# A GNN layer with residual layernorm on one core: POOL resets its DMA state ahead of the drain that closes the block

## The chip, the cores and the metric

The kernel runs on one core of one Trainium2 chip. The metric is the device time of one execution in microseconds; for the kernel before, the median of three timed runs is 774.76 us.

## The reference

One layer of message passing over a graph of 100,000 nodes with 128 features each and 25,000 edges, whose destinations are sorted, then a residual and a layernorm without weights:

```python
edge_input = jnp.concatenate([node_features[src], node_features[dst]], axis=-1)
h = jax.nn.relu(edge_input @ msg_w1 + msg_b1)
message = h @ msg_w2 + msg_b2
messages = jax.ops.segment_sum(message, dst, num_segments=node_features.shape[0])
update_input = jnp.concatenate([node_features, messages], axis=-1)
u = jax.nn.relu(update_input @ upd_w1 + upd_b1)
x = _layernorm(x + (u @ upd_w2 + upd_b2), axis=-1)
```

## The kernel before

The program is one block with a body for each engine. The nodes are cut into 49 groups of 2048 (`GROUPS`), the edges into 49 groups of 512. A loop over the groups treats every node as if it had no incoming edge and stores its row to `out`; for the edges it gathers the rows of sources and destinations, forms the messages, sums them by destination with a scan, computes the update of the destination again, now with its messages, and scatters the 512 rows over those that the nodes' pass stored.

SP issues the plain loads and stores. POOL issues everything that goes through an index: `gather(g)` issues four indirect DMAs into `src_x` (L819) and four into `dst_x` (L824); `scatter_group(g)` issues four from `edge_z` into `out` (L829). The order on POOL is written out by hand: `gather(g)`, and behind it `scatter_group(g - LATE)` with `LATE = 6`, then the last six scatter groups alone. Each of these DMAs increments one of 24 semaphores by 16 when it has landed: `src_gathered`, `dst_gathered` and `scattered`, eight each (`AHEAD = 8`).

Behind the last scatter POOL waits until every scatter has landed (L914 and L915, one wait for each of the eight `scattered` semaphores). Then it waits for `any_far_made` (L917) and reads the flag `any_far` (L918). Here the flag is zero, so a loop that would scatter kept rows is passed over and POOL only increments a counter (L935).

There the body of POOL ends. The block itself then closes: every engine has a drain, and all five meet at a barrier of two semaphores. These instructions carry line 82 in the profile. The other four engines' drains are in front of the same barrier; POOL's drain is the last thing that POOL does ahead of it. A like group of drains opens the program and carries line 946.

Of the kernel before, what the change touches and what calls it, by code (L numbers as in the profile page):

```python
# [33 lines left out]
def gnn_resnorm(nc, x, src, dst, msg_w1, msg_b1, msg_w2, msg_b2, upd_w1, upd_b1, upd_w2, upd_b2, out):  # L34
# [47 lines left out]
    with ExitStack() as ctx:  # L82
# [724 lines left out]
        def _(pool):  # L807
# [126 lines left out]
            with pool.Else():  # L934
                pool.sem_inc(waits_passed, 1)  # L935


_INS = ["x", "src", "dst", "L0_gnn_msg_w1", "L0_gnn_msg_b1", "L0_gnn_msg_w2", "L0_gnn_msg_b2",
        "L0_gnn_upd_w1", "L0_gnn_upd_b1", "L0_gnn_upd_w2", "L0_gnn_upd_b2"]
# [17 lines left out]
```

## Time and profile before

| | |
|---|---|
| three timed runs | 774.76, 774.76, 774.88 us (median 774.76) |
| the profiled execution | 773.89 us |
| its span | 772.2 us |
| mean granted TensorE clock in it | 0.974 of full speed |

The span is the stretch between the first and the last instruction in the trace; 773.89 - 772.2 = 1.7 us of the execution lie around it. Where the text gives the moment of an instruction, it is counted from the span's start. A name such as POOLq stands for the queue of POOL's own sequencer, which handles waits, branches, register moves and drains; POOL alone stands for the work that it hands on, the making of DMA descriptors among it.

### The profile page before, as it was taken

What the parts mean: (1) busy time and instruction counts of PE and PEld (TensorE: products, weight loads), DVE (VectorE), ACT (ScalarE), POOL (GpSimd) and SP (SyncE); (2) the same over time, 40 slices, a digit from 0 to 9 for tenths busy, and PEclk for the clock granted to TensorE, in tenths of its full rate; (3) what the DMA queues carried; (4) which work ended last, traced back from release to release, by engine and by line L of the source; (5) the groups of instructions that cost most, each with busy time, mean ns of one, the idle gap of its engine ahead of it and who ended that gap; (6) DMA issues with size and microseconds to landing.
All of it is one profiled execution on the core that took longest, in us unless ns stands there. A gap on an engine that the chain in (4) does not pass through costs nothing.

```text
span 772.2 us, 14660 instructions
## 1 busy us (share of the span) xinstructions
PE 695.6 (90%) x4440; PEld 581.0 (75%) x4521; DVE 687.9 (89%) x1505; ACT 654.1 (85%) x1429; POOL 575.6 (75%) x599
## 2 busy tenths in 40 slices
PE   2999999999999999999999999989889889899610
PEld 2788888888888888888888888878778778788400
DVE  4799999999999999999999999989889898899520
ACT  1699999999999999999999999989889889899630
POOL 5777777777777777777777777777777777777773
PEclk9999999999999999999999999999999999999865
DMA  5857656666566566566665665665556565533430
GB/s 149 284 174 231 217 177 218 221 204 212 196 225 216 178 221 221 186 212 214 214 217 182 227 219 179 216 208 182 204 185 219 168 229 190 197 112 104 151 106 19
DMA packets 43744, 148.33 MB, mean 192 GB/s; under 512 B 13760, under 2 KB 21650, under 8 KB 31123
## 3 DMA queue, kind: packets, MB, share of 16 engines
q1 hardware_dynamic: 24849, 110.37, 40.2%
q0 software_dynamic: 18816, 37.01, 16.4%
q8 instruction: 37, 0.61, 0.3%
q14 instruction: 42, 0.34, 0.1%
HBM read 84.79 MB, written 64.30 MB: 193 GB/s over the span
## 4 chain that ended last, share of the span: by engine, by line
PE 44%; POOL 23%; issue 10%; DMA 2%; POOLq 1%; DVE 0%; ACT 0%; ACTq 0%
PE out_ps L382 15%; PE turned_ps L342 8%; POOL src_x L819 8%; POOL out L829 8%; POOL dst_x L824 8%; PE pre_ps L350 3%; PE pre_ps L347 3%; PE pre_ps L348 3%; PE edge_ps L401 3%; PE out_ps L369 2%; PE edge_ps L347 2%; PE edge_ps L350 2%; PE edge_ps L348 2%; DMA dst_x<-in_x,dst_t 1%; POOLq L834 1%
## 5 line engine op out<-in xcount | busy, mean ns | idle before, releaser
L512 ACT ACTIVATE node_z<-node_z,shift,scale 128x128 f32<-128x128 f32 x735 | 302.9, 487 | 0.0
L829 POOL DMA_INDIRECT out<-edge_z,out_t x196 | 195.3, 997 | 59.7 <-issue 58.2
L819 POOL DMA_INDIRECT src_x<-in_x,src_t x192 | 187.0, 974 | 58.5 <-issue 54.9
L824 POOL DMA_INDIRECT dst_x<-in_x,dst_t x192 | 183.7, 957 | 58.5 <-issue 57.3
L382 PEld LDWEIGHTS out_ps<-w_out,node_u 128*128 128x128 f32 x1568 | 206.8, 192 | 6.8 <-ACT node_u L494 0.7
L382 PE MATMUL out_ps<-w_out,node_u 128*128 128x128 f32 x1568 | 206.8, 275 | 4.1
L614 DVE BATCH_NORM_STATS2 stats<-node_z 128x6 f32<-128x256 f32 x392 | 149.4, 422 | 1.8
L593 DVE TENSOR_TENSOR node_xT<-turned_ps,node_xT 128x512 fp32r<-128x512 f32 x196 | 134.3, 685 | 11.4 <-ACT node_xT L486 5.3
L609 DVE TENSOR_TENSOR node_z<-out_ps,node_x 128x512 f32<-128x512 f32 x196 | 133.1, 679 | 5.1 <-PE out_ps L382 5.0
L494 ACT ACTIVATE node_u<-pre_ps,b_u 128x512 f32<-128x512 f32 x196 | 133.6, 682 | 3.6 <-PE pre_ps L350 2.7
L486 ACT ACTIVATE node_xT<-turned_ps 128x512 fp32r<-128x512 f32 x196 | 114.8, 586 | 8.0 <-PE turned_ps L342 8.0
L342 PE MATMUL turned_ps<-ident,node_x 128*128 128x128 f32 x784 | 118.1, 274 | 0.0
L347 PE MATMUL pre_ps<-node_xT,upd_parts 128*128 128x512 f32 x196 | 113.9, 581 | 0.0
L342 PEld LDWEIGHTS turned_ps<-ident,node_x 128*128 128x128 f32 x784 | 96.9, 141 | 16.7
L350 PE MATMUL pre_ps<-node_xT,upd_parts 128*128 128x512 f32 x196 | 82.5, 421 | 0.2 <-DVE node_xT L593 0.2
L348 PE MATMUL pre_ps<-node_xT,upd_parts 128*128 128x512 f32 x196 | 77.0, 393 | 0.0
L653 DVE TENSOR_TENSOR_SCAN summed<-same,summed,edge_m 128x512 f32<-128x512 bf16 x48 | 60.8, 1268 | 3.8 <-ACT edge_m L524 3.8
L369 PE MATMUL out_ps<-b_parts,ones 128*128 128x512 bf16 x164 | 62.9, 383 | 0.0
L634 DVE TENSOR_SCALAR edge_z<-edge_z,scale,shift 128x128 f32<-128x128 f32 x196 | 62.0, 388 | 0.0
L500 ACT ACTIVATE edge_u<-edge_pre,b_u 128x512 f32<-128x512 f32 x49 | 35.5, 724 | 30.7 <-DVE edge_pre L661 30.7
L382 PE MATMUL out_ps<-w_out,edge_u 128*128 128x128 f32 x392 | 52.0, 276 | 4.1 <-ACT edge_u L500 4.1
L350 PEld LDWEIGHTS pre_ps<-node_xT,upd_parts 128*128 128x128 f32 x196 | 36.8, 188 | 23.2 <-DVE node_xT L593 16.8
(95 smaller groups left out, 961.4 us busy)
## 6 DMA issues: line engine op xcount, KB each, us to landing
node_x<-in_x SPq DMA_DIRECT2D x49, 1024.0 KB, 5.3
out<-node_z SPq DMA_DIRECT2D x48, 1024.0 KB, 4.1
same<-goes_on SPq DMA_DIRECT2D x49, 128.0 KB
out<-edge_z,out_t POOLq DMA_INDIRECT x196
src_x<-in_x,src_t POOLq DMA_INDIRECT x192
dst_x<-in_x,dst_t POOLq DMA_INDIRECT x192
out<-node_z SPq DMA_DIRECT2D x1, 832.0 KB
w_upd<-in_L_gnn_upd_w SPq DMA_DIRECT2D x1, 128.0 KB, 4.9
```

The source lines that it names most:

```text
L342: c = pe.transpose(turned_ps[:, bank, j * P:(j + 1) * P], rows[:, q, first + j, :], ident[:, :])
L347: pe.matmul(to, weight[LOW], xT[:, HIGH, :], start=start, stop=False)
L350: return pe.matmul(to, weight[HIGH], xT[:, LOW, :], start=False, stop=stop)
L382: y = pe.matmul(out_ps[:, bank, j * P:(j + 1) * P], u[:, j * P:(j + 1) * P], w_out[:, :], start=False, stop=(j == QUAD - 1), skip_group_ch ...
L494: act.activation(node_u[:, k % 2, :], pre_ps[:, k % 2, :], ACT.Relu, bias=b_u[:, :]).then_inc(u_done, 1)
L512: scaled = act.activation(z, z, ACT.Identity, bias=shift[:, t % 2, b:b + 1], scale=scale[:, t % 2, b:b + 1])
L593: dve.tensor_tensor(to[:, LOW, :], turned_ps[:, place % 2, :], to[:, HIGH, :], ALU.subtract).then_inc(low_made, 1)
L609: dve.tensor_tensor(z, out_ps[:, place % 2, :].rearrange("p (j f) -> p j f", j=QUAD), rows, ALU.add).then_inc(z_done, 1)
L614: s = dve.bn_stats(stats[:, t % 2, b0 + j:b0 + j + 2, :].rearrange("p b s -> p (b s)"), z[:, j:j + 2, :].rearrange("p b f -> p f b"))
L819: pool.indirect_dma_start(src_x[:, q, j, :], None, x[:, :], bass.IndirectOffsetOnAxis(ap=src_i[:, c + j:c + j + 1], axis=0)).then_inc(src_ ...
L824: pool.indirect_dma_start(dst_x[:, q, j, :], None, x[:, :], bass.IndirectOffsetOnAxis(ap=dst_i[:, c + j:c + j + 1], axis=0)).then_inc(dst_ ...
L829: pool.indirect_dma_start(out[:, :], bass.IndirectOffsetOnAxis(ap=index[:, j:j + 1], axis=0), rows[:, j, :], None, bounds_check=N - 1, oob ...
```

## The change

One call is added at the end of POOL's body, behind the branch on `any_far`. It is a drain with a flag: POOL holds until its older instructions are done, and then drops what it has recorded of the DMAs that it issued, for the semaphores of a range. No range is given here, so it is that of the kernel's own semaphores, 96 to 255, 160 of them. [...] The waits for the DMAs are those that stand ahead of it (L914 to L917).

```diff
             with pool.Else():
                 pool.sem_inc(waits_passed, 1)
 
+            pool.dma_reset()
+
```

In the program that is built, POOL gets two instructions: the drain with the flag, and one unconditional branch from there to the instructions that close the block, since the end of the body now has an instruction of its own. Every row on PE, DVE, ACT and SP is the same as before, and no instruction on POOL moves. POOL's closing drain (L82) stays where it is, straight behind the two.

## Rows read from the trace of the kernel before

**Rows 1.** The page: span, and the busy time of each engine.

```profile
span 772.2 us, 14660 instructions
PE 695.6 (90%) x4440; PEld 581.0 (75%) x4521; DVE 687.9 (89%) x1505; ACT 654.1 (85%) x1429; POOL 575.6 (75%) x599
```

**Rows 2.** Stretches: busy us of PE, PEld, DVE, ACT, POOL; PEclk, DMA share, GB/s.

```profile
755.00:761.00 6.00, 0.00 (x0) 0.00 (x0) 0.00 (x0) 0.00 (x0) 4.74 (x5) 0.50 0.15 49
761.00:762.80 1.80, 0.00 (x0) 0.00 (x0) 0.00 (x0) 0.00 (x0) 0.00 (x0) 0.50 0.04 10
762.80:772.20 9.40, 0.00 (x0) 0.00 (x0) 0.00 (x0) 0.00 (x0) 0.00 (x0) 0.50 0.00 0
```

**Rows 3.** Timeline of the end: start us, length us, engine, line, operation.

```profile
737.53 1.16 PE L382 MATMUL out_ps<-w_out,edge_u 128*128 128x128 f32 x8 [2.90 <-ACT edge_u L500]
740.84 0.28 ACT L506 ACTIVATE std<-stats,eps 128x4 f32<-128x4 f32 x1
741.57 1.11 DVE L634 TENSOR_SCALAR edge_z<-edge_z,scale,shift 128x128 f32<-128x128 f32 x4
760.00 0.97 POOL L829 DMA_INDIRECT out<-edge_z,out_t  x1 [0.30 <-issue]
```

**Rows 4.** Line 918 on POOL's queue: duration ns, start us.

```profile
L918 POOLq TENSOR_LOAD <-any_far x1: 296/296/296, 762.2 to 762.2; - x1
L918 POOLq COMPARE_BRANCH  x1: 50/50/50, 762.5 to 762.5; - x1
```

**Rows 5.** Line 82, the close of the block: duration ns, first and last start us.

```profile
L82 POOLq EVENT_SEMAPHORE  x2: 17/17/17, 772.0 to 772.1; - x2
L82 PEldq DRAIN  x1: 1188/1188/1188, 737.5 to 737.5; - x1
L82 ACTq DRAIN  x1: 837/837/837, 740.3 to 740.3; - x1
L82 DVEq DRAIN  x1: 1147/1147/1147, 741.6 to 741.6; - x1
...
L82 SPq DRAIN  x1: 7/7/7, 745.7 to 745.7; - x1
L82 POOLq DRAIN  x1: 9211/9211/9211, 762.8 to 762.8; - x1
L82 SPq EVENT_SEMAPHORE  x1: 17/17/17, 772.2 to 772.2; - x1
```

**Rows 6.** Line 946, the drains that open the program, and POOL's other small ones.

```profile
L946 DVEq DRAIN  x1: 10/10/10, 0.1 to 0.1; - x1
...
L946 POOLq INC_SWDGE_SEM  x1: 31/31/31, 0.2 to 0.2; - x1
...
L946 POOLq DRAIN  x1: 193/193/193, 0.5 to 0.5; - x1
```

**Rows 7.** The page's DMA issues of POOL: line's tiles, count.

```profile
out<-edge_z,out_t POOLq DMA_INDIRECT x196
src_x<-in_x,src_t POOLq DMA_INDIRECT x192
dst_x<-in_x,dst_t POOLq DMA_INDIRECT x192
```

**Rows 8.** The gathers of the first group on POOL, from the first 30 us.

```profile
L824 POOL DMA_INDIRECT dst_x<-in_x,dst_first x4 | 4.3, 1081 | 1.2 <-issue 1.2
L819 POOL DMA_INDIRECT src_x<-in_x,src_first x4 | 4.0, 992 | 6.4 <-DMA dst_first<-in_dst 5.5 <-issue 0.9
```

**Rows 9.** DMA traffic from 765 us to the end of the span.

```profile
DMA packets 0, 0.00 MB, mean 0 GB/s; under 512 B 0, under 2 KB 0, under 8 KB 0
```

## The prediction

> **What bounds the kernel now.** I first read the page's head. PE is busy for 90% of the span and DVE for 89% [rows 1]: over most of the time this is a balanced pipeline, and nothing at the end of a body can touch it. So what counts is the end of the span, and the table by stretches shows it: from 762.8 to 772.2 us no engine does any work and the DMA share is 0.00 [rows 2]. From 765 us on there is not one DMA packet [rows 9]. The kernel's work is over some 9.4 us before its span is.
>
> The timeline says when each engine had its last work [rows 3]. PE ends at 737.53 + 1.16 = 738.7 us, ACT at 741.1, DVE at 742.7, and POOL makes the descriptors of the last scatter until 760.00 + 0.97 = 760.97 us. Only POOL is in the end's way. The reader should follow its queue from there: at 762.2 us it loads `any_far` (0.30 us) and branches (0.05 us) [rows 4], so the waits for all scatters have passed 1.2 us after the last one was made. At 762.8 its drain begins, the one that closes the block, and it takes 9211 ns [rows 5]: 762.8 + 9.2 = 772.0. Then come two barrier instructions of 17 ns at 772.0 and 772.1, the other engines are let go at 772.2, and that is the span. The chain of work that the page prints stops at the last scatter, as it counts no queue instruction; the queue's own rows must be read for this case. The path that sets the end is therefore last scatter, landing, flag, POOL's drain, barrier. What is taken from that drain comes off the time one for one, because SP, which waits last of the others, stands at the barrier from 745.7 us on [rows 5].
>
> **What that drain does with 9.2 us.** The neighbours in the same rows say what it isn't. PE's drain starts at 737.5 and takes 1188 ns, so it ends where PE's last matmul ends (738.7). ACT's ends at 740.3 + 0.84 = 741.1 and DVE's at 741.6 + 1.15 = 742.7, again with the engine's last instruction [rows 3, 5]. SP's takes 7 ns. POOL's starts 1.8 us after its last work and after all of its DMAs have been waited for, with no packet left [rows 9], and yet takes 9211 ns. At the start of the program the same instruction on POOL takes 193 ns [rows 6], at a time when POOL has issued no DMA. Between the two lie 196 + 192 + 192 DMAs [rows 7] and 8 more in the first group [rows 8], 588 in all, on 24 semaphores. So 9211 - 193 = 9018 ns depend on something that POOL kept from its DMAs. Divided over the semaphores it is 376 ns each, over the DMAs 15 ns each; the trace doesn't tell which is the unit. Either would be what a sequencer pays that goes through a list of DMAs and looks each up, though all are done.
>
> The Trainium skill (PSUM — Partial Sum Buffer, Engine vs sequencer instructions) says that a drain waits for the engine to go fully idle. PE, ACT and DVE agree to 0.1 us; POOL's 9.2 us fit it only if POOL is still busy with something that has no row.
>
> **The change part by part.** It adds a drain with the flag that drops POOL's record, and one branch; it removes nothing. No wait is added for another engine, no DMA is moved, and nothing is queued behind the call but the closing drain and the barrier. What it does to the closing drain is the whole question.
>
> - The closing drain then finds no record, as the opening one did. 9211 ns become 193 ns: -9.02 us. Its bounds: 193 ns, if all of the record is gone, and 9211 ns, if none of what it pays for is in that record. I take 193, by the row of the same instruction on the same engine with an empty record.
> - The reset itself has no row. From below: a drain that does nothing takes 7 to 10 ns on SP and DVE [rows 5, 6]. From above, if it goes through its 160 semaphores at the 31 ns of the one row that changes POOL's record of a semaphore [rows 6], 5.0 us; the remaining case, that it goes through the DMAs as the closing drain does, is a rival below. I take 0.4 us: the 193 ns of a drain on this sequencer, and as much again for clearing. That choice is an estimate nearer to the drain's row than to 160 single steps, since one instruction clears a range.
> - The branch: 50 ns, by L918's [rows 4]. It lies on the path, as does the reset.
>
> Nothing hides either of the two, and they lie behind the last landing. Sum: -9.02 + 0.40 + 0.05 = -8.57 us. Against its own execution, 773.89 becomes 765.3; the median of the timed runs is 774.76, 0.87 above the profiled one, and since the term is a fixed stretch at the end I take the sum off the median: 774.76 - 8.57 = 766.2 us. The 1.7 us around the span stay as they are.
>
> A page has a price for something like the reset: the Trainium skill (Runtime: NRT & Kernel Launch, The ~15µs preamble/postamble breakdown) gives about 1.5 us for a reset of 51 semaphores behind a kernel, 29 ns each, which for 160 would be an estimate of 4.7 us, and a time of 770.5. No row here shows that stretch.
>
> **The rivals.**
>
> *The reset is dear, and still pays.* With 5.0 us for it the sum is -9.02 + 4.96 + 0.05 = -4.0 us: 770.8 us. Or the closing drain keeps a part of its cost. For it speaks the range of 160 semaphores, more than six times the 24 that had DMAs; against it, that it is one instruction. Up to 773.2 us belongs here, a gain of more than 0.2% (1.55 us, about what a measurement of this kernel tells from no change).
>
> *The cost moves or stays.* Either the 9.2 us are real work behind the descriptors, without rows, and the first drain to come pays them, the one with the flag; or they depend on something that the reset leaves alone, and the closing drain pays them as before. For it speaks that a drain holds until older work is done, and that three engines' rows show just that. Against it, that POOL made its last descriptors 1.8 us before, and that no packet moves. The price: 0.19 us for the drain that is cheap, 0.05 for the branch, up to 0.5 us with a reset of its own: 775.0 to 775.3 us. This is what the rule on drains gives, from the Trainium skill's page on PSUM (same section), if it is taken to cover POOL here.
>
> *Slower: the list is gone through twice.* The flagged drain goes through the DMAs as a plain one does, 9.2 us, and what it clears isn't what the closing drain goes by, which pays 9.2 us again: 774.76 + 9.2 + 0.05 = 784.0 us. The place is the 762.8 us mark. It decides as soon as reset and closing drain together take over 9.21 + 1.55 = 10.8 us, 5.4 us each. For it speaks that both are drains on one sequencer; against it, the 193 ns at the start: this sequencer has a fast way where the record is empty. A reset that paid 376 ns for each of 160 semaphores would even cost 60 us; I count it in here.
>
> **How the numbers follow.** Cheap reset and empty closing drain: 0.65, predicted time 766.2. Its own range is 765.4 to 768.0: from -8.97 (a reset of 10 ns, and 40 ns of branch) with 0.4 us for the scatter of medians, to a reset of 2 us. Dear reset or half a gain, 768.0 to 773.2: 0.15. Moves or stays: 0.11. Twice: 0.09. The first two make 0.80 for faster by over 0.2%, the third is 0.11 for within 0.2%, and 0.09 is left for slower. The range that holds 8 in 10 is that of the first two cases, 765.4 to 773.2.
>
> **What the profile of the changed kernel would show.** If I am right: POOL's queue has two drains behind the branch of L918 at about 762.8 us, a short one on the added line and one of about 0.2 us on L82; the barrier's two instructions follow at about 763.5, and the span is near 763.6; every row ahead of 762 us is as before, with 588 DMAs made at the same pace. If the added line shows 9 us and L82 0.2, the cost moved; if the added line is short and L82 still 9 us, it isn't in the record; if both are long, it is the slow rival. The prediction would also be wrong if the reset took effect on the time behind the span, which the rows can't show: then the time outside the span would leave its 1.7 us.

## The result and the profile after

The changed kernel takes 767.84 us (median of 6 runs, 765.78 to 771.03), the kernel before 774.82 us (median of 6, 773.31 to 777.08). The ratio is 0.9895, with an interval of 0.9874 to 0.9916: faster by 1.05%, about 8.1 us by the ratio and 7.0 us by the medians. The profiled execution takes 766.81 us with a span of 765.2 us, so 1.6 us lie around the span, as before (1.7).

The two rows that the prediction turned on, the added line and the close of the block in the changed kernel (duration ns, first and last start us):

```profile
L937 POOLq DRAIN  x1: 292/292/292, 764.6 to 764.6; - x1
```

```profile
L82 POOLq EVENT_SEMAPHORE  x2: 17/17/17, 765.0 to 765.1; - x2
...
L82 SPq DRAIN  x1: 7/7/7, 748.5 to 748.5; - x1
L82 POOLq DRAIN  x1: 50/50/50, 764.9 to 764.9; - x1
L82 SPq EVENT_SEMAPHORE  x1: 17/17/17, 765.1 to 765.1; - x1
```

POOL's closing drain went from 9211 ns [rows 5] to 50 ns, and the reset ahead of it takes 292 ns. What stands in front of the two in the changed kernel is the load of the flag:

```profile
L918 POOLq TENSOR_LOAD <-any_far x1: 297/297/297, 764.0 to 764.0; - x1
L918 POOLq COMPARE_BRANCH  x1: 50/50/50, 764.4 to 764.4; - x1
```

From that load to the end of the span it was 772.2 - 762.2 = 10.0 us [rows 1, 4, 5]; now it is 765.2 - 764.0 = 1.2 us. So the end of the program is shorter by 8.8 us. But the load itself comes 1.8 us later than before (764.0 against 762.2), and this is why the two profiled spans differ by 7.0 us and not by 8.8.

The 1.8 us can't come from an instruction that runs at 764.6 us. The timelines of POOL show where they arose. The same scatter stands at 510.27 us in the kernel before and at 510.50 in the changed one; forty scatters further it is 663.18 against 665.35. First the kernel before:

```profile
510.27 1.00 POOL L829 DMA_INDIRECT out<-edge_z,out_t  x1 [0.30 <-issue]
...
663.18 1.00 POOL L829 DMA_INDIRECT out<-edge_z,out_t  x1 [0.30 <-issue]
```

and the changed kernel, with its last scatter:

```profile
510.50 1.00 POOL L829 DMA_INDIRECT out<-edge_z,out_t  x1 [0.30 <-issue]
...
665.35 1.00 POOL L829 DMA_INDIRECT out<-edge_z,out_t  x1 [0.30 <-issue]
...
761.80 0.97 POOL L829 DMA_INDIRECT out<-edge_z,out_t  x1 [0.30 <-issue]
```

The pages' groups for the gathers of `dst_x` say what became longer: before, then after (busy us, mean ns | idle before).

```profile
L824 POOL DMA_INDIRECT dst_x<-in_x,dst_t x192 | 183.7, 957 | 58.5 <-issue 57.3
```

```profile
PE 702.6 (92%) x4521; PEld 582.8 (76%) x4521; DVE 688.0 (90%) x1505; ACT 654.5 (86%) x1429; POOL 577.5 (75%) x599
...
L824 POOL DMA_INDIRECT dst_x<-in_x,dst_t x192 | 186.0, 969 | 58.5 <-issue 57.3
```

The same 192 gathers took 12 ns more each on average, and POOL's busy time went from 575.6 us [rows 1] to 577.5, by 1.9 us, about as much as its last scatter is late. The mean hides that it isn't all of them. Between the two scatters shown above, most of the lateness comes from four single gathers. Three of them, first as they stand in the kernel before:

```profile
522.97 1.11 POOL L824 DMA_INDIRECT dst_x<-in_x,dst_t  x1 [0.30 <-issue]
...
584.28 1.13 POOL L824 DMA_INDIRECT dst_x<-in_x,dst_t  x1 [0.30 <-issue]
...
645.47 0.94 POOL L824 DMA_INDIRECT dst_x<-in_x,dst_t  x1 [0.30 <-issue]
```

and the same three in the changed kernel:

```profile
523.23 1.50 POOL L824 DMA_INDIRECT dst_x<-in_x,dst_t  x1 [0.30 <-issue]
...
584.83 1.65 POOL L824 DMA_INDIRECT dst_x<-in_x,dst_t  x1 [0.30 <-issue]
...
646.92 1.49 POOL L824 DMA_INDIRECT dst_x<-in_x,dst_t  x1 [0.30 <-issue]
```

With the fourth (0.94 us before, 1.20 after, at 616.09) they make 1.7 us; what stretches them isn't known. (PE's count, 4440 before and 4521 after, is a matter of missing records.)

These rows also show what paces the kernel, which the head of the page hides. POOL counts as 75% busy, but its queue hardly ever waits for anybody. In the changed kernel (us in total, times, longest):

```profile
POOL dst_x L824 <- issue: 58.5, 192, 0.3
POOL out L829 <- issue: 58.2, 191, 0.3
POOL src_x L819 <- issue: 56.4, 185, 0.3
POOL src_x L819 <- DMA dst_first<-in_dst: 5.4, 1, 5.4
```

Behind 568 of the 588 DMAs lie 0.30 us in which nothing is being waited for; the gaps behind the others are put down to a signal of another engine or of a DMA, but are no longer. 577.5 us of work and 58.5 + 58.2 + 56.4 = 173.1 us of these gaps make 750.6 us, the first gather starts at 7.6, and the 19 other gaps add 5.7. Less 1.7 us of POOL's work that lies ahead of the first gather, that is 762.2 us, and the last scatter ends at 762.8. POOL is serial from its first gather to its last scatter, and the closing drain came on top.

### The profile page after: what moved, and what is told of

The parts are those of the page before. It is cut to its first block, busy times and chain, and to the rows that moved or that the text cites. A ratio compares the mean times of both kernels' runs of the same rounds, so it can differ in the third digit from the quotient of the medians.

```text
span 765.2 us, 14742 instructions
## 1 busy us (share of the span) xinstructions
PE 702.6 (92%) x4521; PEld 582.8 (76%) x4521; DVE 688.0 (90%) x1505; ACT 654.5 (86%) x1429; POOL 577.5 (75%) x599
## 4 chain that ended last, share of the span: by engine, by line
PE 61%; POOL 24%; issue 10%; DMA 2%; POOLq 1%; SPq 1%; DVE 0%; ACT 0%
PE out_ps L382 19%; PE turned_ps L342 12%; POOL out L829 8%; POOL dst_x L824 8%; POOL src_x L819 8%; PE pre_ps L350 5%; PE out_ps L369 5%; PE pre_ps L347 4%; PE pre_ps L348 4%; PE edge_ps L401 4%; PE edge_ps L347 3%; PE edge_ps L350 3%; PE edge_ps L348 3%; DMA dst_x<-in_x,dst_t 1%; POOLq L834 1%
## 5 line engine op out<-in xcount | busy, mean ns | idle before, releaser
L829 POOL DMA_INDIRECT out<-edge_z,out_t x196 | 194.9, 995 | 59.8 <-issue 58.2
L819 POOL DMA_INDIRECT src_x<-in_x,src_t x192 | 187.3, 976 | 58.5 <-issue 55.5
L824 POOL DMA_INDIRECT dst_x<-in_x,dst_t x192 | 186.0, 969 | 58.5 <-issue 57.3
L369 PE MATMUL out_ps<-b_parts,ones 128*128 128x512 bf16 x245 | 94.2, 384 | 0.0
```

Source lines behind the costliest of these rows:

```text
L819: pool.indirect_dma_start(src_x[:, q, j, :], None, x[:, :], bass.IndirectOffsetOnAxis(ap=src_i[:, c + j:c + j + 1], axis=0)).then_inc(src_ ...
L824: pool.indirect_dma_start(dst_x[:, q, j, :], None, x[:, :], bass.IndirectOffsetOnAxis(ap=dst_i[:, c + j:c + j + 1], axis=0)).then_inc(dst_ ...
L829: pool.indirect_dma_start(out[:, :], bass.IndirectOffsetOnAxis(ap=index[:, j:j + 1], axis=0), rows[:, j, :], None, bounds_check=N - 1, oob ...
```

## The experiments

The times here are of kernels that ran beside the kernel before on the same chip. It took 775.87 us (median of 17) for the first four, 775.64 (median of 7) for the first curve, twice the semaphores and the earlier scatters, and 775.17 (one run) for the two further kernels of the curve.

**The changed kernel again, for a narrower gain.** Nothing is edited.

> The changed kernel itself, timed again to narrow the gain. If the gain is only the tail (9211 ns become 292 + 50 ns plus the branch), it is 8.8 us, a ratio of 0.9887, and what the first comparison missed of it is variation of the pipeline ahead of 762 us. If the reset delays the body in some way, the gain stays near 7.0 us, 0.9910.

Measured: 767.59 us (6 runs, 765.1 to 769.71), a ratio of 0.9883 with an interval of 0.9863 to 0.9903. That is 0.9887, the ratio of the tail alone, within its interval; 0.9910 lies outside. In this run's profile the body was late again (its last scatter starts at 764.67 us, with POOL busy for 580.2 us), and the drains took the same:

```profile
L937 POOLq DRAIN  x1: 292/292/292, 767.5 to 767.5; - x1
...
L82 POOLq DRAIN  x1: 50/50/50, 767.8 to 767.8; - x1
```

So the gain agrees with the tail's 8.8 us. What varies from run to run is when the last scatter is made. Over seven profiled executions with the same order of work in the body the busy time of POOL and that moment go together: 575.6 and 760.00 us (before), 577.1 and 761.67 (twice the semaphores, below), 577.5 and 761.80 (after), 578.0 and 762.58 (plain drain), 578.2 and 762.47 (reset of one semaphore), 578.7 and 763.15 (no drain), 580.2 and 764.67 (this run). 4.6 us more in the one go with 4.7 us in the other. Three of the late ones have no reset (twice the semaphores, plain drain, no drain), so the reset isn't what makes the body late.

**A plain drain instead of the reset.** Is it the flag, or would any drain do?

```diff
-            pool.dma_reset()
+            pool.drain()
```

> A plain drain stands in place of the reset. If the flag is what saves the time, the added drain takes 9.2 us and the block's own is left with 0.05 to 0.2 us: the time is that of the kernel before, within 0.4 us. If any first drain made the closing one cheap and was cheap itself, the time would be near 766. If a plain drain does not empty the record, both take 9.2 us: about 784.

Measured: 776.53 us (10 runs), a ratio of 1.0006 (0.9995 to 1.0017): no change. The plain drain pays in full, to the nanosecond, and leaves the closing one with nothing to do (the rows of the two lines, duration ns, start us):

```profile
L937 POOLq DRAIN  x1: 9211/9211/9211, 765.4 to 765.4; - x1
...
L82 POOLq DRAIN  x1: 40/40/40, 774.6 to 774.6; - x1
```

So a drain does empty whatever it pays for, and it has to pay first. Only the one with the flag drops it unpaid. It stands in the same place and takes 0.29 us, so the 9.2 us aren't work that every drain there has to wait for. Whether the plain drain looks through a list, or settles something for each DMA that the flag lets it skip, the rows can't tell; "record" is used below for either.

**No drain on POOL at all.** The kernel before, without the reset, and a block that closes with a barrier of semaphores alone.

```diff
-        block = ctx.enter_context(nc.Block())
+        block = ctx.enter_context(nc.Block(no_gpsimd_drain=True))
```

> The kernel before, with a block that closes without POOL's drain and with no reset. If the drain is the whole cost, it saves 9.2 us, 0.4 us more than the reset does: a ratio of 0.988. If the end of an execution has to settle POOL's record anyway, the cost shows behind the span: the time outside the span grows from 1.7 to about 11 us and nothing is gained.

Measured: 766.65 us (4 runs, 766.26 to 767.76), a ratio of 0.9877 (0.9857 to 0.9897). Its profiled execution takes 767.76 us with a span of 766.1: 1.7 us around the span, so nothing is paid later either. From the load of the flag (765.4 us) to the end of the span it is 0.7 us, against 1.2 with the reset. By the rows this end is about 0.5 us shorter than with the reset; by the times the two can't be told apart, as the intervals overlap almost wholly.

**A reset of one semaphore that no DMA uses.** Does the range matter, and what does it cost?

```diff
-            pool.dma_reset()
+            pool.dma_reset(range(any_far_made.num, any_far_made.num + 1))
```

> The reset is given a range of one semaphore on which no DMA counts (any_far_made). If the record is dropped as a whole, whatever the range, the closing drain takes 50 ns as with the full range, and the time is about 8.8 us below before. If the record is dropped by semaphore, the closing drain keeps its 9.2 us and the time is that of before. The reset itself: 292 ns if its price doesn't hang on the range, 20 to 50 ns if it goes by 160 semaphores.

Measured: 766.87 us (4 runs), a ratio of 0.9885 (0.9861 to 0.9909). The rows of the two drains:

```profile
L937 POOLq DRAIN  x1: 74/74/74, 765.3 to 765.3; - x1
...
L82 POOLq DRAIN  x1: 50/50/50, 765.4 to 765.4; - x1
```

The closing drain is down to 50 ns though no semaphore of a DMA was in the range: what the drain pays for is dropped as a whole. The description of the change speaks of the semaphores of a range; for what the closing drain pays, the range made no difference. It did for the reset's own price: 74 ns for one semaphore, above the 20 to 50 ns expected, and 292 for 160. If the price grows evenly between these two points, that is (292 - 74) / 159 = 1.4 ns for each.

**A curve of plain drains.** What does a drain pay for? The kernel before, with further drains in its body, each behind waits for every DMA issued so far, so that none is in flight.

```diff
                 if g >= LATE:
                     scatter_group(g - LATE)
+                if g in (0, 1, 3, 5, 9, 17, 33):
+                    for q in range(min(g + 1, AHEAD)):
+                        last = max(k for k in range(g + 1) if k % AHEAD == q)
+                        pool.wait_ge(src_gathered[q], gathered(last))
+                        pool.wait_ge(dst_gathered[q], gathered(last))
...
+                    pool.drain()
```

> The kernel before with plain drains on POOL behind groups 0, 1, 3, 5, 9, 17 and 33, each after waits for all DMAs issued so far, beside the closing one. DMAs issued since the drain ahead: 8, 8, 16, 16, 48, 96, 192 and 204. If a drain pays by DMA, 15 ns each: 0.3, 0.3, 0.4, 0.4, 0.9, 1.7, 3.1 and 3.3 us. If it pays by semaphore in use since the last drain, 376 ns each (2, 2, 4, 4, 12, 20 to 24, 24, 24 of them): 0.9, 0.9, 1.7, 1.7, 4.7, 7.7 to 9.2, 9.2, 9.2 us. If it goes through a list of fixed capacity, the durations rise and then stay level at 9.2 us.

Measured, by the rows of the added line (behind groups 0, 1, 9, 17 and 33; those behind 3 and 5 took 1344 ns each; then the closing one):

```profile
L920 POOLq DRAIN  x1: 842/842/842, 22.0 to 22.0; - x1
...
L920 POOLq DRAIN  x1: 701/701/701, 39.5 to 39.5; - x1
...
L920 POOLq DRAIN  x1: 3967/3967/3967, 154.4 to 154.4; - x1
...
L920 POOLq DRAIN  x1: 7887/7887/7887, 285.3 to 285.3; - x1
...
L920 POOLq DRAIN  x1: 7887/7887/7887, 543.2 to 543.2; - x1
...
L82 POOLq DRAIN  x1: 9194/9194/9194, 814.8 to 814.8; - x1
```

For 8 DMAs since the drain ahead it is 701 ns, for 96 it is 7887: (7887 - 701) / 88 = 82 ns a DMA, and 701 - 8 x 82 leaves about 50 ns, the price of the empty drain. 16 and 48 DMAs lie on the same line to 20 ns (1344 and 3967). The very first drain of the body doesn't: with 8 DMAs it took 842 ns, 141 more than the second with as many, for a reason that these rows don't show. But 192 DMAs cost no more than 96, and 204 cost 9194 ns, as much as the 588 of the kernel before. So a drain pays by DMA, but only for the last hundred or so. None of the three expected rows is right as it stood: the price for one is five times the 15 ns, and the level isn't flat.

The whole run takes 826.11 us, 50.5 more than the kernel before. By POOL's timeline its idle time at the seven places is 51.0 us longer than the usual 0.30 us each: 24.0 us of it are the drains and 27.0 the waits ahead of them. What is put on POOL's queue comes out at the end of the kernel.

**Twice the semaphores.** The kernel before, with 48 semaphores for the same 588 DMAs; `gathered(g)` counts rounds of 16 groups, and every wait and increment takes the semaphore of `g % (2 * AHEAD)`.

```diff
-            sems(n, AHEAD) for n in ("src_gathered", "dst_gathered", "scattered"))
+            sems(n, 2 * AHEAD) for n in ("src_gathered", "dst_gathered", "scattered"))
...
-            return 16 * QUAD * (g // AHEAD + 1)
+            return 16 * QUAD * (g // (2 * AHEAD) + 1)
```

> The kernel before with 48 instead of 24 semaphores for POOL's 588 DMAs, no reset. By semaphore: the closing drain takes 0.2 + 48 x 0.376 = 18.2 us, and the time is 9 us above before. By DMA, or by a list of fixed capacity: 9.2 us as before.

Measured: 775.54 us, one run, and for the closing drain the row

```profile
L82 POOLq DRAIN  x1: 9211/9211/9211, 764.5 to 764.5; - x1
```

Twice as many semaphores for the same DMAs changed neither the price nor the level.

**More of the curve.** Two more sets of places: groups 5, 14, 24, 35, 47 in one kernel, 5, 18, 33 in the other.

```diff
-                if g in (0, 1, 3, 5, 9, 17, 33):
+                if g in (5, 14, 24, 35, 47):
```

> The kernel before with plain drains on POOL behind groups 5, 14, 24, 35 and 47, after waits for all DMAs so far; 48, 108, 120, 132, 144 and at the end 36 DMAs since the drain ahead. The first curve gave 0.05 us + 82 ns for each of 8 to 96 DMAs. By a record that loses its oldest entries only when its room is short: 4.0, 8.9 and then about 9.2 us or less, with 3.0 us at the end. By a drain that pays for each DMA since the last drain without limit: 4.0, 8.9, 9.9, 10.9, 11.8 and 3.0 us, which the 7.9 us of 192 DMAs speak against.

> The same with drains behind groups 5, 18 and 33: 48, 156, 180 and at the end 204 DMAs since the drain ahead, 48, 204, 384 and 588 in all. If what is left in the record depends on where POOL stands in its list and not on when it was last emptied, the drain at 384 takes 7.9 us and the one at the end 9.2 us, as at the same totals of the first curve. If it depends on the number since the last drain alone, the one at 384 gives a new value between those two.

Measured, the first kernel (behind groups 14, 24, 35, 47, and the end):

```profile
L920 POOLq DRAIN  x1: 8918/8918/8918, 219.4 to 219.4; - x1
...
L920 POOLq DRAIN  x1: 7887/7887/7887, 385.7 to 385.7; - x1
...
L920 POOLq DRAIN  x1: 8872/8872/8872, 567.1 to 567.1; - x1
...
L920 POOLq DRAIN  x1: 7887/7887/7887, 762.3 to 762.3; - x1
...
L82 POOLq DRAIN  x1: 2982/2982/2982, 819.7 to 819.7; - x1
```

and the second, its drain behind group 33 (the one behind group 18 took 8872 ns, the closing one 9194):

```profile
L920 POOLq DRAIN  x1: 8867/8867/8867, 521.3 to 521.3; - x1
```

The two kernels took 824.58 and 805.48 us, one run each. With 50 ns and 82 a DMA, each duration can be read as a number of DMAs that were still on POOL's record. The quotients come within half a DMA of the multiples of four in the last line, and POOL issues its DMAs in fours:

| DMAs since the drain ahead | 36 | 48 | 96 | 108 | 120 | 132 | 144 | 156 | 180 | 192 | 204 | 588 |
|---|---|---|---|---|---|---|---|---|---|---|---|---|
| drain, ns | 2982 | 3967 to 3985 | 7887 | 8918 | 7887 | 8872 | 7887 | 8872 | 8867 | 7887 | 9194 | 9211 |
| still on record, worked out | 36 | 48 | 96 | 108 | 96 | 108 | 96 | 108 | 108 | 96 | 112 | 112 |

A drain that pays for every DMA since the last one, without limit, is out: 120 DMAs cost 1.0 us less than 108. What was expected of a record with limited room held, 4.0 and 8.9 us, 9.2 or less, and 3.0 at the end; that it is the oldest entries that go is assumed, not shown. Up to 108 every DMA is paid for; beyond that 96, 108 or 112 are, so between 24 (120 - 96) and 476 (588 - 112) entries had been taken off on the way. It isn't a matter of where POOL stands in all: behind group 33, with 384 DMAs issued in both kernels, 192 since the last drain cost 7887 ns and 180 cost 8867. Each round of the loop adds 12 DMAs, and the middle of the table alternates: 96 are left of 120, 144 and 192, 108 of 132, 156 and 180. That looks as if 24 entries went in every second round, but no run tested it, and it doesn't give the 112 at the end of the program. What makes POOL take entries off on its way stays open.

**Scatters earlier, with the reset.** The tail behind the last gather is six groups of scatters. Would fewer be shorter?

```diff
-LATE = 6
+LATE = 4
```

> The changed kernel with LATE = 4 instead of 6, so that four groups of scatters and not six are left behind the last gather. If the tail from the last gather to the end is POOL's serial queue (24 DMAs of 1.28 us each), taking 8 of them ahead saves up to 10 us beyond the reset: about 757. If POOL then waits earlier in its queue for DVE and the store of the following group, gathers come later, PE waits for them, and the gain is smaller or a loss.

Measured: 783.11 us (4 runs), a ratio of 1.0117 (1.0077 to 1.0156): slower than before, by about 15 us against the changed kernel. The timeline of POOL shows the wait ahead of the first scatter (start us, us, and in brackets the idle time ahead):

```profile
69.87 1.00 POOL L829 DMA_INDIRECT out<-edge_z,out_t  x1 [11.00 <-issue]
```

and one of 5.5 us for a store's landing follows at 768.59 us:

```profile
768.59 0.97 POOL L829 DMA_INDIRECT out<-edge_z,out_t  x1 [5.46 <-DMA out<-node_z]
```

POOL's busy time is unchanged, 577.3 us. 11.0 + 5.5 us of idle time on POOL, in place of the usual 0.30 each, came out at the end almost whole (its last scatter starts at 777.51 us, 15.7 later than in the changed kernel). Taking DMAs ahead gains nothing on a queue that has no idle time to fill. The reset and the closing drain are 293 and 50 ns here too.

## Why the prediction was right, and where it was off

- **What sets the end.** Right: nothing but POOL's drain stands between the load of the flag and the barrier, and what was taken from it came off the end of the rows one for one (8.8 us); the timed medians, 7.0 and 8.3 us lower, agree within their scatter. The plain drain in its place gave the 9.2 us back, leaving the drain out took them away.
- **The closing drain, 9211 to 193 ns.** The mechanism held: the record is empty and the drain is short. The size was off by 0.14 us; it takes 50 ns (40 behind a plain drain). The opening drain of 193 ns was taken as the price of an empty record; at 0.5 us POOL's last constant memset is still running (0.12 us from 0.50), and the drain may have held for that. No run tested it. The first drain in the body of the first curve was 141 ns over its like with no memset near, in the further curves only 18 ns (3985 against 3967), so what adds to a first drain stays open.
- **The reset, 0.40 us.** Measured 0.29. The upper bound of 31 ns a semaphore was far off: 1.4 ns, if the price grows evenly. That the row of 31 ns is the price of a change to POOL's record was read from its name; no run shows it.
- **What the drain pays for.** 376 ns a semaphore or 15 ns a DMA, the text said; it is neither. It is 82 ns for each of the DMAs still on record, here 112 of 588. Dividing by the total number was the mistake. The sum didn't need the unit.
- **The sum, -8.57 us.** Measured in the rows -8.8: closing drain -9.16, reset +0.29, and some 0.1 for the branch and the steps between. Both prices of drains had been set too high, by 0.14 and 0.11 us. The predicted ratio, 766.2 / 774.76 = 0.9889, lies in both intervals.
- **The time, 766.2 us.** The medians are 767.84 and 767.59, 1.4 to 1.6 above. That is the step that missed: it took every row ahead of 762 us as it was, and 0.4 us for the scatter of medians. The last scatter moves by over 4 us with the time that POOL takes to make its descriptors. That the medians still lie within 765.4 to 768.0, the range of the case that came true, is in part luck: its upper end had been set for a reset of 2 us, not for a later body. "Nothing at the end of a body can touch it" was right, but "a balanced pipeline" wasn't the reading: PE at 90% is not what sets the pace, POOL at 75% and 0.30 us behind each DMA is.
- **The rivals.** The cost that moves: a plain drain does exactly that, at 9211 ns, and the flagged one doesn't. The cost that stays: the closing drain fell to 50 ns. The rule that a drain waits for its engine to go idle (the Trainium skill, PSUM — Partial Sum Buffer, Engine vs sequencer instructions) holds for PE, ACT and DVE [rows 3, 5]; on POOL the measurement decides: 9.2 us without work or packets, by the number of DMAs on record. The list gone through twice, 376 ns for each of 160 semaphores, and the dear reset of 5.0 us: all fell with the 292 ns. The estimate of 4.7 us by the Trainium skill's figure for a reset of 51 semaphores (Runtime: NRT & Kernel Launch, The ~15µs preamble/postamble breakdown) is sixteen times what this reset takes; that figure is for another stretch, which no run here shows.

## What to carry to other kernels

Read the queue rows behind the last instruction that counts as work: a drain there can be 1% of a kernel, and the chain of work doesn't show it. In this kernel, whose DMAs from POOL all go through an index for 128 rows each, a drain on POOL costs 50 ns and 82 ns for each DMA still on its record, up to 9.2 us, though all had landed; other kinds of DMA weren't tried. Where all of them have been waited for, a reset ahead of it, or a block without POOL's drain, takes that away. Both were tried only at the end of a program, with no DMA from POOL behind them. And where POOL issues most of the DMAs, add the 0.30 us behind each to its busy time before calling another engine the bound.

## What was not expected of the hardware

- The record that a drain pays for is limited: by its duration 96, 108 or 112 entries in all cases above 108 DMAs, never more.
- A reset of one semaphore without DMAs (74 ns) takes away what the closing drain pays for all of them. Whether that also holds for a DMA under way wasn't tried.
- The durations of the drains repeat to the nanosecond between kernels (9211 three times, 7887 four times), while the body around them varies by microseconds.
